# Batch 0 of an attention and mixture-of-experts kernel: its normalisation first, second halves of its keys and queries behind its first scores, and matmuls of constants ahead of them

### What is the reference?

```
x = x + attention(layernorm(x), Wq, Wk, Wv, Wo)
x = x + experts(layernorm(x), gate_w, gate_b, w1, b1, w2, b2)

# attention, per head, causal over the 256 tokens (scanned in chunks of 64 in the reference)
A = ((q * 16**-0.5) @ k.T) ** 2 * causal
o = (A @ v) / (A.sum(-1) + 1e-5)
y = concat(o) @ Wo

# experts
scores = softmax(x @ gate_w + gate_b); top 2 of 8 kept
for i in range(8): out = where(w_i > 0, relu(x * w_i @ w1[i] + b1[i]) @ w2[i] + b2[i], out)
```

### What does the change do?

Five things are changed, all of them at the start.

1. VectorE normalises batch 0 directly after its own statistics; those of batch 1 follow. The clearing of the second value buffer, the ones in both, and two small tables move behind the first halves of queries and keys. The statistics of batches 4 and 5 move to period 1, and GpSimd's roots of batches 2 to 5 move accordingly.
2. The second halves of batch 0's keys and queries are projected into the bank `av`, which holds nothing before the first `weigh`. They stand behind the first score group. VectorE, and no longer ScalarE, copies both halves of the queries.
3. On TensorE the rest of `first_period` is reordered: batch 1 is transposed ahead of batch 0's values, and batch 1's values and batch 2's transposes stand ahead of the fourth score group.
4. Wo is loaded by SyncE's queue behind batch 1's input instead of ScalarE's queue; Wq goes ahead of batch 1. The small results of the gate go to the bank `p7`, and Wo is transposed behind batch 0's transposes (`turn_output`).
5. Before that, TensorE multiplies constants into a bank of `sc` that the first scores overwrite (`stay_busy`): six times at first and four times behind the gate's centring. The results are not used.

```diff
--- before.py
+++ after.py
@@ -188,6 +188,10 @@
         counted = p7[:, NTK * DE:NTK * DE + (PT + 1) * E]
+        first_k = [p5[:, 0:L], av[:, 0:L]]
+        first_q = [p6[:, 0:L], av[:, L:2 * L]]
+        turned, centred, gated = p7[:, 0:D], p7[:, D:DE], p7[:, DE:DE + E]
         up_bank = [[sc[:, 0, :], sc[:, 1, :]], [sc[:, 2, :], sc[:, 3, :]]]
@@ -319,8 +323,14 @@
             sp.dma_start(wk_sb[:, :], Wk).then_inc(wk_in, 16)
+            sp.dma_start(wq_sb[:, :], Wq).then_inc(wq_in, 16)
             load_x(1)
-            sp.dma_start(wq_sb[:, :], Wq).then_inc(wq_in, 16)
+            by_half = Wo.rearrange("(g c x) n -> g c x n", g=NG, x=2 * HD)
+            for c in range(GH):
+                for g in range(NG):
+                    at = STRIP * c + 2 * HD * g
+                    sp.dma_start(wo_sb[at:at + 2 * HD, 0:D], by_half[g, c]).then_inc(wo_in, 16)
             sp.dma_start(wv_sb[:, 0:D], Wv).then_inc(wv_in, 16)
@@ -389,25 +399,18 @@
         def _(act):
-            by_half = Wo.rearrange("(g c x) n -> g c x n", g=NG, x=2 * HD)
-            for c in range(GH):
-                for g in range(NG):
-                    at = STRIP * c + 2 * HD * g
-                    act.dma_start(wo_sb[at:at + 2 * HD, 0:D], by_half[g, c]).then_inc(wo_in, 16)
...
@@ -450,50 +453,52 @@
                 act.wait_ge(done, 1)
-                nc.scalar.activation(k_sb[0][0][:, h * L:(h + 1) * L], p5[:, h * L:(h + 1) * L], ACT.Copy,
+                nc.scalar.activation(k_sb[0][0][:, h * L:(h + 1) * L], first_k[h], ACT.Copy,
                                      scale=parity[:, 0:1]).then_inc(ready, 1)
-            def half_queries(h, done, ready):
-                act.wait_ge(done, 1)
-                nc.scalar.copy(q_sb[0][:, h * L:(h + 1) * L], p6[:, h * L:(h + 1) * L]).then_inc(ready, 1)
+            copy_gate()
             copy_xnT(0)
-            copy_gate()
+            copy_woT()
             act.wait_ge(dve_const, 2)
             half_keys(0, half_k, half_k_ready[0])
-            copy_woT()
-            half_queries(0, half_q, half_q_ready)
             copy_gated_output()
-            act.wait_ge(dve_const, 5)
+            def first_period():
+                square(0, 0)
+                act.wait_ge(q_ready, 1)
+                half_keys(1, k_done, k_ready[0])
+                copy_xnT(1)
+                square(0, 1)
+                act.wait_ge(dve_const, 5)
+                place_v(0)
+                copy_q(1)
+                square(0, 2)
+                part_k(1)
+                place_v(1)
+                square(0, 3)
+                copy_xnT(2)
...
@@ -619,7 +624,9 @@
                     scatter(send + 1)
-                if roots1 is not None and roots1 > 0:
+                if p == 1:
+                    norm1_root(ln1_count(PAIR), slice(PAIR, 2 * PAIR))
+                if roots1 is not None and roots1 > 2:
                     norm1_root(ln1_count(PAIR * roots1), slice(PAIR * roots1, PAIR * roots1 + PAIR))
@@ -627,6 +634,8 @@
                     mask(core, 2)
+                if roots1 == 2:
+                    norm1_root(ln1_count(2 * PAIR), slice(2 * PAIR, 3 * PAIR))
                 if send is not None and p < NB:
@@ -676,22 +685,11 @@
             nc.vector.tensor_scalar_add(centre[:, :], ident[:, :], -1.0 / D).then_inc(dve_const, 1)
-            for b in range(PAIR):
-                norm1_stats((b,), b + 1)
+            norm1_stats((0,), 1)
             norm1_apply(0)
-            dve.wait_ge(pool_step, 3)
-            nc.vector.tensor_scalar(upto[:, :, :], ties[0:1, :, :].rearrange("p a b -> p b a"), 0.0, None, ALU.is_gt)
-            nc.vector.tensor_scalar(tile_row[:, :], tile_i[:, :], float(P), None, ALU.mult)
+            norm1_stats((1,), 2)
             nc.vector.memset(v_ext[0][:, :, :, :, :], 0.0)
             nc.vector.memset(onehot[:, :, :], 0.0).then_inc(dve_const, 1)
-            nc.vector.memset(v_ext[1][:, :, :, :, :], 0.0).then_inc(dve_const, 1)
-            dve.wait_ge(dve_const, 4)
-            for i in range(2):
-                for r in range(2):
-                    last = nc.vector.memset(v_ext[i][:, :, r, :, SUB * r + HD:SUB * r + HD + 1], 1.0)
-            last.then_inc(dve_const, 1)
-            dve.wait_ge(dve_const, 5)
             def part_k(b):
...
+            def half_queries(h, done, ready):
+                dve.wait_ge(done, 1)
+                nc.vector.tensor_copy(q_sb[0][:, h * L:(h + 1) * L], first_q[h]).then_inc(ready, 1)
             def gate_x(b):
@@ -953,11 +955,22 @@
                 if p == 0:
+                    half_queries(0, half_q, half_q_ready)
                     half_keys(0, half_k_ready[0], half_k_ready[1])
                     norm1_apply(1)
+                    nc.vector.memset(v_ext[1][:, :, :, :, :], 0.0).then_inc(dve_const, 1)
+                    half_queries(1, q_done, q_ready)
+                    dve.wait_ge(dve_const, 4)
+                    for i in range(2):
+                        for r in range(2):
+                            last = nc.vector.memset(v_ext[i][:, :, r, :, SUB * r + HD:SUB * r + HD + 1], 1.0)
+                    last.then_inc(dve_const, 1)
+                    half_keys(1, k_ready[0], k_ready[1])
+                    dve.wait_ge(pool_step, 3)
+                    nc.vector.tensor_scalar(upto[:, :, :], ties[0:1, :, :].rearrange("p a b -> p b a"), 0.0, None, ALU.is_gt)
+                    nc.vector.tensor_scalar(tile_row[:, :], tile_i[:, :], float(P), None, ALU.mult)
                     norm1_stats((2, 3), ln1_count(2))
-                    half_keys(1, k_ready[0], k_ready[1])
-                    norm1_stats((4, 5), ln1_count(4))
                     gate_x(0)
@@ -970,6 +983,8 @@
                     norm1_apply(nxt)
+                if p == 1:
+                    norm1_stats((4, 5), ln1_count(4))
                 if late is not None:
@@ -1097,8 +1112,6 @@
                     after(pe, u_ready, b)
-                    if b == 0:
-                        pe.wait_ge(gate_made, 3)
                 v, half = v_ext[b % 2], gg * L
@@ -1110,7 +1123,11 @@
                 pe.wait_ge(xn_ready, b + 1)
-                after(pe, q_ready, b)
+                if b == 1:
+                    pe.wait_ge(half_q_ready, 1)
+                else:
+                    after(pe, q_ready, b)
                 for j in range(NTK):
@@ -1127,14 +1144,18 @@
                 last.then_inc(k_done, 1)
-            def project_half(bank, weight, h, done):
-                mm(bank[:, h * L:(h + 1) * L], weight[:, h * P:(h + 1) * P], xnT[0][:, :]).then_inc(done, 1)
+            def project_half(out, weight, h, done):
+                mm(out, weight[:, h * P:(h + 1) * P], xnT[0][:, :]).then_inc(done, 1)
             def project_v(b):
                 after(pe, x2_ready, b - 2)
                 after(pe, raw_ready, b)
+                if b == 0:
+                    pe.wait_ge(gate_made, 3)
+                    pe.wait_ge(wv_in, 16)
                 for j in range(NTK):
@@ -1163,44 +1184,52 @@
                 pe.wait_ge(gate_in, 16)
-                mm(av[:, 0:E], centre[:, :], gw_sb[:, :]).then_inc(gate_step, 1)
+                mm(centred, centre[:, :], gw_sb[:, :]).then_inc(gate_step, 1)
+            def turn_output():
                 pe.wait_ge(wo_in, GH * NG * 16)
-                transpose(p7[:, 0:D], wo_sb[:, 0:D]).then_inc(gate_step, 1)
+                pe.wait_ge(gate_made, 1)
+                transpose(turned, wo_sb[:, 0:D]).then_inc(gate_step, 1)
             def gate_output():
                 pe.wait_ge(gate_made, 2)
-                mm(av[:, E:2 * E], woT[:, :], wv_sb[:, D:DE]).then_inc(gate_step, 1)
+                mm(gated, woT[:, :], wv_sb[:, D:DE]).then_inc(gate_step, 1)
+            def stay_busy(n):
+                for _ in range(n):
+                    mm(sc[:, 0, :], ones[:, :], ones[:, :].unsqueeze(1).broadcast_to([P, 4, P]))
+            pe.wait_ge(pool_step, 1)
+            stay_busy(6)
             pe.wait_ge(dve_const, 2)
+            centre_gate()
+            stay_busy(4)
             transpose_xn(0)
-            centre_gate()
+            turn_output()
             pe.wait_ge(wk_in, 16)
             pe.wait_ge(xnT_ready, 1)
-            project_half(p5, wk_sb, 0, half_k)
+            project_half(first_k[0], wk_sb, 0, half_k)
             pe.wait_ge(wq_in, 16)
-            project_half(p6, wq_sb, 0, half_q)
+            project_half(first_q[0], wq_sb, 0, half_q)
             gate_output()
-            pe.wait_ge(half_k_ready[1], 1)
-            project_half(p5, wk_sb, 1, k_done)
             def first_period():
                 score_group(0, 0)
-                pe.wait_ge(half_q_ready, 1)
-                project_half(p6, wq_sb, 1, q_done)
-                pe.wait_ge(wv_in, 16)
+                project_half(first_k[1], wk_sb, 1, k_done)
+                project_half(first_q[1], wq_sb, 1, q_done)
+                transpose_xn(1)
                 project_v(0)
                 score_group(0, 1)
```

(58 more changed lines are left out.)

### Where does the old version spend its time?

One profiled execution on the slowest core, in us unless ns is written; L12 is line 12 of the kernel. 1 busy time (PEld: TensorE's weight loads), 2 busy tenths in 40 slices (PEclk: granted clock), 3 DMA queues, 4 the chain that ended last, 5 costly groups with the idle time before them and its releaser, 6 DMA issues.

```text
span 273.0 us, 8984 instructions
## 1 busy us (share of the span) xinstructions
PE 245.6 (90%) x3045; PEld 199.5 (73%) x3045; DVE 195.5 (72%) x711; ACT 169.9 (62%) x315; POOL 166.0 (61%) x190
## 2 busy tenths in 40 slices
PE   0989999999999999999999999666998999999993
PEld 0666777777777767767767767435998999999993
DVE  4643466787799899899799798759878655555562
ACT  1386767767767767767777776544456556556550
POOL 6263364564786786786677667850477775455454
PEclk9999999999999999999999999998999999999998
DMA  5799999999600000000000000456666489777500
GB/s 152 227 342 353 352 356 352 352 335 357 196 25 22 2 22 21 2 23 22 2 20 23 2 22 20 116 134 175 185 166 169 119 241 283 180 211 178 150 29 9
DMA packets 31692, 40.57 MB, mean 149 GB/s; under 512 B 3442, under 2 KB 24468, under 8 KB 31648
## 3 DMA queue, kind: packets, MB, share of 16 engines
q1 hardware_dynamic: 29120, 35.69, 43.9%
q0 software_dynamic: 2272, 4.25, 4.5%
q10 hardware_dynamic: 256, 0.07, 0.1%
HBM read 17.98 MB, written 22.48 MB: 148 GB/s over the span
## 4 chain that ended last, share of the span: by engine, by line
PE 69%; ACT 16%; POOL 5%; issue 4%; DVE 3%; DMA 1%; SPq 0%; DVEq 0%; ACTq 0%; POOLq 0%
PE sc L1068 33%; PE p L1068 24%; ACT scores L416 16%; PE av L1068 9%; PE p L1071 3%; POOL expert_rows L594 2%; POOL scores L566 2%; DMA rows<-in_L_attn_hidden_states 1%; POOL out L607 1%; DVE scaled L768 0%; POOL rstd L583 0%; DVE logit L770 0%; DVEq L296 0%; DVE u_sb L718 0%; DVE xn L662 0%
## 5 line engine op out<-in xcount | busy, mean ns | idle before, releaser
L416 ACT ACTIVATE scores<-sc 128x1536 f32<-128x1536 f32 x64 | 92.8, 1451 | 47.0 <-PE sc L1068 47.0
L566 POOL TENSOR_SCALAR_AFFINE_SELECT scores<-scores 128x1024 f32<-128x1024 f32 x64 | 71.3, 1115 | 47.7 <-ACT scores L416 47.1
L1068 PE MATMUL sc<-q_sb,k_sb 32*128 32x256 f32 (+1 forms) x1024 | 60.9, 350 | 10.9 <-ACT scores L416 7.4
L1068 PEld LDWEIGHTS sc<-q_sb,k_sb 32*128 32x128 f32 x1024 | 48.5, 186 | 28.5 <-issue 18.3
L607 POOL DMA_INDIRECT out<-y_sb,xr x39 | 38.4, 983 | 27.6 <-DVE y_sb L1009 22.5
L1068 PE MATMUL av<-scores,v_ext 128*32 128x256 f32 (+1 forms) x1024 | 48.7, 329 | 0.9 <-POOL scores L566 0.9
L516 ACT ACTIVATE hT<-sc,b_sb 128x128 f32<-128x128 f32 x78 | 24.6, 364 | 35.7 <-PE sc L1068 34.9
L1068 PE MATMUL sc<-xwT,w_t 128*128 128x128 f32 x312 | 42.0, 279 | 0.0
L1068 PEld LDWEIGHTS av<-scores,v_ext 128*32 128x32 f32 x1024 | 28.8, 110 | 16.2 <-POOL scores L566 1.4
L997 DVE TENSOR_SCALAR hT<-sc,b_sb 128x128 f32<-128x128 f32 x78 | 23.8, 347 | 21.6 <-PE sc L1068 18.4
L594 POOL DMA_INDIRECT expert_rows<-rows,slot_i x32 | 32.8, 1024 | 10.7 <-issue 7.3
(11 more groups left out here) (136 smaller groups left out, 322.9 us busy)
## 6 DMA issues: line engine op xcount, KB each, us to landing
expert_rows<-pad_rows SPq DMA_DIRECT2D x11, 1572.0 KB, 18.3
w_t<-in_L_ffn_w SPq DMA_DIRECT2D x39, 256.0 KB, 3.5
xr<-expert_rows SPq DMA_DIRECT2D x39, 65.5 KB, 2.7
rows<-in_L_attn_hidden_states SPq DMA_DIRECT2D x16, 128.0 KB, 3.2
out<-y_sb,xr POOLq DMA_INDIRECT x39, 3.0
b_sb<-in_L_ffn_b SPq DMA_DIRECT2D x1, 512.0 KB, 5.8
expert_rows<-rows,slot_i POOLq DMA_INDIRECT x32, 2.4
wo_sb<-in_L_attn_Wo ACTq DMA_DIRECT2D x8, 8.0 KB, 2.4
```

The source lines that it names most:

```text
L416: nc.scalar.activation(scores[g][:, :, :, :].rearrange("p c a t -> p c (a t)"), sc[:, :, 0:SW], ACT.Square, scale=Q_SCALE).then_inc(square ...
L566: nc.gpsimd.affine_select(out=scores[g][:, :, 0:2, :], in_=scores[g][:, :, 0:2, :], compare_op=ALU.is_ge, fill=0.0, base=0, pattern=[[0, G ...
L1068: return nc.tensor.matmul(o, lhsT=l, rhs=r, start=start, stop=stop)
```

### How long did it take before?

| what | us |
|---|---|
| median of three runs | 274.76 (274.31 to 275.97) |
| profiled execution, device time | 274.99 |
| its span in the trace | 273.0 |
| TensorE, matmuls busy | 245.6 (90%) |
| VectorE busy | 195.5 (72%) |
| ScalarE busy | 169.9 (62%) |
| GpSimd busy | 166.0 (61%) |

### What was expected?

Bound by TensorE's scores and projections with ScalarE's squaring between them. Batch 1's first square at 23.8 instead of 24.45 gave -0.65 us: 274.34 on the profile, 274.1 on the median, range 272.3 to 275.9.

### What happened to the run time?

The edit saved 0.67% of the run time.

The changed kernel took 274.21 us, the median of 20 runs (270.73 to 275.94), beside 274.75 for the kernel before, measured with it (20 runs, 273.74 to 275.97). The ratio is 0.9933 [0.9906, 0.996]. The ratio leaves out runs over 1.5% above the fastest, here seven of the changed kernel's slower lot, so the medians of all runs stand beside it: they give 0.998. Either is within 1%, as forecast, and the time is in the range.

The account below looks back on a forecast made before the run.

Parts of the forecast that it names:

- Batch 0 normalised first: VectorE at the start: batch 0's application near 5.0 instead of 5.81, 0.8 us early, lost again waiting for Wo.
- Wo on SP: Wo's loads on SyncE's queue: last issue 6.7, landing 8.7, Wo's transposing at 8.75 instead of 7.33, losing 1.4 us.
- The ten matmuls: TensorE's fills before Wo lands: 0.24 to 0.5 us each, done ahead of 8.75, costing nothing; may buy the clock.
- The clock: TensorE's clock at the start: rises during the fills, falls at 9.7 after Wo's transposing, is back at 13.1.
- The forecast's course: Likeliest case: clock rises in the fills, is low for the first scores; -0.65 us, 274.1, chance 0.45.
- The first square: ScalarE's first square of batch 0: at 12.65 instead of 13.11, behind slow scores of 1.67 us.
- The next four: Squares up to batch 1's first, (1,0): square 1 at 15.8, gap 2.9 before the fourth, (1,0) 23.8, before 24.45.
- The rest unchanged: Work behind batch 1's first square (24.45 before): same order, so what is won or lost stays to the end.
- the prediction's own sign: Test named beforehand: if the end moves by other than batch 1's first square did, taking the later part unchanged is wrong.
- The first rival: Clock holds through the wait for Wo: square 0 at 11.7, batch 1's first 1.95 early, 272.8; chance 0.27.
- The collision: Ahead of the fourth square: batch 2's root, a mask and application fall together near 17.4; gap 2.9, without it 2.6.
- The second rival: Clock never rises before the first scores: square 0 at 13.5, taken at +0.6 us, 275.4; chance 0.23.

Follow-up runs that it names:

- e4: Changed kernel with batch 1's statistics again ahead of batch 0's application: 273.87 us, ratio 0.9949 to the kernel before.
- e3: Changed kernel with Wo transposed behind the first projections and its product with the gate behind the first scores: 270.71 us, ratio 0.9847 to the kernel before.
- e5: Changed kernel with Wo's eight loads back on ScalarE's queue: 270.26 us, ratio 0.9828 to the kernel before.
- e8: Changed kernel with Wo issued behind Wv and the inputs of batches 2 and 3 on SP: 276.72 us, ratio 1.0068 to the kernel before.
- r1_look: Changed kernel unedited, a later single profiled execution: 274.21 us, span 272.5.
- e6: Changed kernel with the second half of the keys projected ahead of the first scores: 274.01 us, ratio 0.9951 to the kernel before.
- e1: Changed kernel without its ten matmuls of constants: 275.06 us, ratio 1.0024 to the kernel before.
- e2: Changed kernel with six more matmuls of constants between batch 0's transposes and Wo's transposing: 272.25 us, ratio 0.9915 to the kernel before.

### Why was the prediction right, and where it was not?

**Batch 0 normalised first.** Right: the application ran at 4.87 instead of 5.81 and won nothing, since the turn still waited for Wo; e4 takes it back and the turn stays within 0.17.

**Wo on SP.** The mechanism is right and shown from three sides (e3, e5, e8). The size was off: the last of the eight issues started at 6.5, where 6.7 was written, and landing took about 1.6 us, below the nearest rows' 2.0 and 3.1, so the turn ran at 8.14 to 8.30, not 8.75.

**The ten matmuls.** 0.43 us each at the slow clock, 0.25 in r1_look at the fast: within the bounds 0.24 and 0.5, and free. What they bought was the clock, as the prediction said they might.

**The clock.** The forecast's course is r1_look's: it rises in the fills (4.40) and is lost for the scores. But it fell at 7.81, still inside Wo's wait, where 9.7, a microsecond behind the turn, was written; and it came back at 14.64, not 13.1 (e6: 12.08). The one fall of before had lasted 3.4 us; here it lasted 3.41 in e6 and 6.83 in r1_look.

**The first square** stood at 12.68 (forecast 12.65): Wo's landing 0.5 early and the pace of keys and queries, slow from the start instead of for one record of four, cancelled, by luck. **The next four**: square 1 at 16.31 instead of 15.8, by the later clock; the gap ahead of the fourth 2.88 (forecast 2.9), and (1,0) at 24.36 instead of 23.8. So that course is worth -0.09, where the sum said -0.65; the step that failed is the low clock, its fall and its 3.4 us, taken from one row. **The rest unchanged** failed by the prediction's own sign: the end moved by 4.0 where (1,0) moved by 2.74, and in r1_look by 0.5 where (1,0) moved by 0.09. That this run took just 274.21 is therefore luck too: more of it comes from behind the start than from the start.

**The first rival** was given 0.27 and 272.8. Of 34 runs of the changed kernel 13 are in its lot, 270.7 to 273.0, and 21 in the other. Its square 0 came at 10.86 and (1,0) at 21.71, 0.8 ahead of what was written, 0.6 of it Wo's earlier landing. The collision is in it as forecast, a gap of 3.06 with batch 2's application taking 1.38 beside a mask:

```profile
16.24 1.12 POOL L571 TENSOR_SCALAR_AFFINE_SELECT scores<-scores 128x1024 f32<-128x1024 f32 x1
16.31 1.38 DVE L671 TENSOR_SCALAR xn<-rows,mv,rstd 128x128 f32<-128x128 f32 x2 [0.85 <-POOL rstd L580]
```

**The second rival** (the clock rises late) is what e1 and e4 show, both with an edit. In e4 the clock rose at 14.47 and (1,0) came at 24.38, where 24.7 was written for a rise at 14.4; in e1, at 16.57, it came 0.49 late, where 0.9 was written for a rise after 15.5.

So 274.1 hit by luck, as the median of a mixture: it lies at the lower edge of the upper lot, which holds 21 of 34 runs. The forecast's course by itself gives about 274.9, the median of that lot and no faster than before, and the first rival's about 272.3; with three lower runs of twelve instead of nine of twenty the median was 274.96. What was right is the reason for the range and for "no change": Wo's wait eats the date, and the clock's course across it sorts the runs. With the pause filled the same reasoning would have put all runs near 272, as e2 shows. The profile of before had both ends of that: a pause of 1.29 that kept the clock and one of 2.08 that lost it; the forecast pause, 1 to 2.6, lay across them, so one course for all runs could not be read from it.

### What carries over to other kernels?

Ahead of a fill for the clock, look at the wait that follows it: work that ends sooner makes that wait longer, and the clock can be lost in the very execution where it rose first (r1_look). Put the load that the first product waits for on a queue of its own, or move its reader behind work that needs other data, before filling time. Where a stage's clock can take two courses, compare the lots of many runs, never two profiles.

### What did the hardware show unasked?

- **A low spell of the clock has no one length.** 3.41 us (before, e6), 6.83 (r1_look; the changed kernel in the experts' part, 181.13 to 187.96), over 10 (e8, 8.67 to 18.91).
- **The column of the granted clock is blind before its first record.** In e1 it shows 1.00 from the start, while keys took 1.06 us at 8.41 and scores 1.67 at 10.84. There durations tell the clock; the column doesn't.
- **VectorE's application waits out GpSimd's masks whole**: 0.57 alone, 1.38 beside one of 1.12, 2.31 beside two of 2.30 in all. The Trainium skill (SBUF — State Buffer, "SBUF: two separate sides") describes an exclusive lock between GpSimd and some VectorE operations under which the later one fully blocks. These rows agree; whether this application is such an operation no run here tests. Masks back to back left it no gap.
- **Where loads are issued from decided a start.** The Trainium skill (DMA: Bandwidth & Descriptors, "Issuing engines are not separate DMA queues") says that a second issuing engine saves only the time of issuing, usually small beside the transfer. Here the eight issues take 3.71 us on SP and a landing 1.6, so the issuing is the larger part, and having them on ScalarE's queue moved the turn by 0.88 us.
